# One accumulator for three value products in an attention-and-convolution layer, scaled and normalised by one VectorE operation

## The chip, the cores and the metric

The kernel runs on one core of a Trainium2 chip. The metric is the device time of one execution in microseconds (us), lower is better. Engines are named as in the profile: PE is TensorE (PEld its weight loads), DVE is VectorE, ACT is ScalarE, POOL is GpSimd, SP is SyncE, which issues most of the DMAs.

## The reference, cut to what matters

The input is a batch of 8 images of 32x32 positions and 768 channels. Each is normalised over groups of channels, projected to queries, keys and values, and the queries and keys are rotated by sine and cosine tables. Twelve heads of 64 channels attend over all 1024 positions, with a mask added to the scores:

```python
qk = jnp.einsum('bnld,bnmd->bnlm', qr, kr) + mask
attn = jax.nn.softmax(qk, axis=-1)
out = jnp.einsum('bnlm,bnmd->bnld', attn, vr)
out = jnp.swapaxes(out, 1, 2).reshape(B, H, W, -1) + lepe
return out @ wo.T + bo
```

`lepe` is a 5x5 depthwise convolution of the values. The result of the projection is added to the input.

## The kernel before, in words

**Steps.** Each of the 8 batches runs 6 steps, one per pair of heads (128 channels): a first, four inner ones in a loop, and a last, which also normalises the next image and is followed by the output projection (`after`). That makes 48 steps. One step holds 16 query tiles (two heads by eight tiles of 128 positions), and beside them it projects keys, queries and values for the next step (`project`, L701), rotates them (L847, L852 on DVE, L512 on POOL) and convolves (taps on ACT, L623, added on POOL, L540, and taps on DVE, L892). The order on each engine is written out by hand in a loop over `i` (0 to 20), and the engines meet through semaphores. Every engine takes its instructions in that order.

**A query tile.** PE computes the scores of tile `i` into `ps` (L736). DVE adds the mask and takes the negative maximum (L941). ACT takes the exponential with its row sum (L648), as `prob`. PE transposes `prob` into `pt` (L749), two tiles later (`LAG = 2`). ACT scales it by 4096 and rounds it to fp16, `pt_hi` (L608); DVE makes the remainder `pt_lo` (L900). Then PE multiplies by the values, one tile later still (`values`).

**Value products.** The values are also split into a high and a low fp16 part, side by side in `v_nat`. For each of the eight key tiles one matmul of 128 columns multiplies `pt_hi` with both parts (L758), into two blocks of 64 PSUM columns of `pv`; then eight matmuls of 64 columns multiply `pt_lo` with the high part alone (L761) into the first block.

**A group.** After every four query tiles `group(g)` turns `pv` into rows of the attention output, `o_nat`. ACT copies the first block, scaled by 1/4096, into `o_hi` (L613). DVE takes the reciprocal of the row sums (L908), adds the scaled second block to `o_hi` as `o_sum` (L909, which frees `pv` for PE's next values, by `s_osum`), and multiplies `o_sum` with the reciprocals, broadcast along the 64 columns, into `o_nat` (L913, `s_on`). There are 4 groups in each step, 192 in all; DVE and ACT have the group of tiles 4g to 4g+3 at `i = 4g + 7`, so groups 0 to 2 stand ahead of score tiles 7, 11 and 15, and group 3 comes at `i = 19`, after the last tile. In the next step PE turns `o_nat` (`turn_outputs`, L771).

**Order around the change.** On DVE a group is followed by L941 of tile `i`, then by the remainders of tile `i - 2`. L847 of the next step's keys comes at `i = 7`, L852 at `i = 8`, L856 at `i = 10`; for the queries at `i = 13`, 14 and 15. In the last step the keys' come 7 later. On ACT the group stands ahead of `pt_hi` of tile `i - 2`. In the last step ACT also rounds the normalised next image, which POOL makes (`apply`, L195), ahead of group 0 (`high`, L200).

Of the kernel before, what the change touches and what calls it, by code (L numbers as in the profile page):

```python
# [18 lines left out]
ALU, ACT = mybir.AluOpType, mybir.ActivationFunctionType  # L19
# [3 lines left out]
HD = C // NH  # L23
P = 128
# [3 lines left out]
NQ = 2 * NK  # L28
# [7 lines left out]
LAG = 2  # L36
# [3 lines left out]
P_SCALE = 4096.0  # L40
# [3 lines left out]
FREE = 1  # L44
# [263 lines left out]
def main(nc, g, xt, mask, gavg_in, out, w_scr):  # L308
    fp32, fp16 = FP32, FP16
    cols, sin_sb, cos_sb, sign, ident = g.cols, g.sin_sb, g.cos_sb, g.sign, g.ident  # L310
    wo_sb, xn, kq, kq_swap, v_sb, pj, s_const = g.wo_sb, g.xn, g.kq, g.kq_swap, g.v_sb, g.pj, g.s_const
    with ExitStack() as ctx:
        def sb(name, shape, dt):
            return ctx.enter_context(nc.sbuf_tensor(name, shape, dt))

        def pb(name, shape, dt):
            return ctx.enter_context(nc.psum_tensor(name, shape, dt))

        def sem(name):
            return ctx.enter_context(nc.semaphore(name))  # L320
# [12 lines left out]
        v_nat = sb("v_nat", [P, NK, 2, 2, HD], fp16)  # L333
# [4 lines left out]
        prob = sb("prob", [P, 3, L], fp32)  # L338
        pt_hi = sb("pt_hi", [P, 2, L], fp16)
        pt_lo = sb("pt_lo", [P, 2, L], fp16)  # L340
        o_hi = sb("o_hi", [P, 2, 4, HD], fp32)
        o_sum = sb("o_sum", [P, 4, HD], fp32)
        o_nat = sb("o_nat", [P, NK, P], fp32)

        v_pad = sb("v_pad", [P, PSIDE, PSIDE], fp32)
# [8 lines left out]

        ps = pb("ps", [P, 2, 2, HALF], fp32)
        pt = pb("pt", [P, 2, HALF], fp32)
        pv = pb("pv", [P, 4, 2, HD], fp32)

        s_ready = sem("s_ready")
        s_mask = [sem(f"s_mask{n}") for n in range(4)]  # L360
# [19 lines left out]
        s_min = sem("s_min")  # L380
# [2 lines left out]
        s_hi = sem("s_hi")  # L383
        s_lo = sem("s_lo")
        s_pv = sem("s_pv")
        s_ohi = sem("s_ohi")
        s_rec = sem("s_rec")
        s_osum = sem("s_osum")
        s_on = sem("s_on")
        s_dw = sem("s_dw")  # L390
        s_mul = sem("s_mul")
# [169 lines left out]
        def _(act):  # L561
# [40 lines left out]
            def step(t, b, j, jn, first, last):  # L602
                def high(i):
                    for h in range(2):
                        act.wait_ge(s_t, t * 2 * NQ + (2 * i + h + 1) + FREE)
                        if h == 0:
                            act.wait_ge(s_pv, t * NQ + max(i - 1, 0) + FREE)
                        nc.scalar.activation(pt_hi[:, i % 2, h * HALF:(h + 1) * HALF], pt[:, h, :], ACT.Copy,  # L608
                                             scale=P_SCALE).then_inc(s_hi, 1)

                def group(g):
                    act.wait_ge(s_pv, t * NQ + 4 * (g + 1) + FREE)
                    nc.scalar.activation(o_hi[:, g % 2], pv[:, :, 0, :], ACT.Copy,  # L613
                                         scale=1.0 / P_SCALE).then_inc(s_ohi, 1)

                def tap_products(k):
                    r, c = k // KS, k % KS
                    if k == 0:
                        act.wait_ge(s_cols, t + 1)
                        act.wait_ge(s_vpad, t + 1)  # L620

                    act.wait_ge(s_add, t * POOL_TAPS + (max(k - 2, 1) if k > 1 else 0) + FREE)
                    nc.scalar.activation(tap[:, k % 2].rearrange("p (r c) -> p r c", c=SIDE),  # L623
                                         v_pad[:, r:r + SIDE, c:c + SIDE], ACT.Identity, scale=dw_cols[:, k:k + 1],
                                         bias=dw_cols[:, COL_LB:COL_LB + 1] if k == 0 else 0.0).then_inc(s_mul, 1)

                def output_high(p, k):

                    act.wait_ge(s_ota, p * 2 + 2 + FREE)
                    nc.scalar.activation(o_split[:, k, 0, :], dw_all[:], ACT.Copy).then_inc(s_othi, 1)  # L630

                late = LATE if last else 0
                own_biases(t + 1, jn)
                for i in range(NQ + 5):
                    for a in range(6):
                        if i == 3 * a + 3 + late and not (last and a > 3):
                            copy_out(t + 1, a)
                    if i >= LAG + 5 and (i - LAG - 5) % 4 == 0:
                        group((i - LAG - 5) // 4)
                    for n in range(2):  # L640
                        if i == 9 + 6 * n + late and not (last and n == 1):
                            rotated_high(t + 1, n)
                    if LAG <= i < NQ + LAG:
                        high(i - LAG)
                    if i < NQ:
                        act.wait_ge(s_min, t * NQ + (i + 1) + FREE)
                        act.wait_ge(s_t, t * 2 * NQ + max(2 * (i - 2), 0) + FREE)
                        nc.scalar.activation(prob[:, i % 3, :], ps[:, i % 2].rearrange("p a n -> p (a n)"), ACT.Exp, scale=-1.0,  # L648
                                             bias=neg_max[:, i:i + 1], accum_out=rowsum[:, i:i + 1]).then_inc(s_exp, 1)
                    if i == 2 and not first:  # L650
                        output_high(t - 1, j - 1)
                    if i < 2:
                        tap_products(i)
                    elif last:
                        for k in {4: (2,), 8: (3,), 9: (4,), 10: (5,), 11: (6,), 12: (7,), 13: (8, 9), 14: (10,),
                                  15: (11,), 16: (12,), 17: (13,)}.get(i, ()):
                            tap_products(k)
                    elif 4 <= i < POOL_TAPS:
                        tap_products(i - 2)
                    elif i in (16, 17):  # L660
                        tap_products(POOL_TAPS - 18 + i)
                    if last and i == 2:
                        g.root(act, b + 1)
                    if last:
                        for c in {4: (0,), 5: (1, 2), 6: (3, 4), 7: (5,)}.get(i, ()):
                            g.high(act, b + 1, c)
                if last:
                    copy_out(t + 1, 4)
                    output_high(t, j)
                    copy_out(t + 1, 5)  # L670
                value_highs(t + 1)
                if last:
                    rotated_high(t + 1, 1)
                act.wait_ge(s_dw, t * DVE_TAPS + DVE_TAPS)
                pad(t)
# [13 lines left out]
        def _(pe):  # L689
# [33 lines left out]
            def step(t, b, j, jn, first, last):  # L723
# [28 lines left out]
                def values(i):  # L752
                    h, g = i // NK, i // 4
                    if i % 4 == 0:
                        pe.wait_ge(s_osum, t * 4 + g + FREE)
                    pe.wait_ge(s_lo, t * 2 * NQ + (2 * i + 2))
                    for k in range(NK):
                        nc.tensor.matmul(pv[:, i % 4].rearrange("p a c -> p (a c)"), pt_hi[:, i % 2, k * P:(k + 1) * P],  # L758
                                         v_nat[:, k, h].rearrange("p a c -> p (a c)"), start=(k == 0), stop=False)
                    for k in range(NK):  # L760
                        mm = nc.tensor.matmul(pv[:, i % 4, 0, :], pt_lo[:, i % 2, k * P:(k + 1) * P],  # L761
                                              v_nat[:, k, h, 0, :], start=False, stop=(k == NK - 1))
                    mm.then_inc(s_pv, 1)

                def turn_outputs(p):

                    pe.wait_ge(s_on, p * 4 + 4)
                    pe.wait_ge(s_lo, p * 2 * NQ + 2 * NQ)
                    for h in range(2):
                        for k in range(4):  # L770
                            mm = nc.tensor.transpose(pt[:, h, k * P:(k + 1) * P], o_nat[:, 4 * h + k, :], ident[:])  # L771
                        mm.then_inc(s_ot, 1)
# [60 lines left out]

        @block.vector
        def _(dve):
            for free in (s_min, s_res, s_pv, s_t, s_oev, s_ota, s_osum, s_exp, s_othi, s_otlo, s_stored, s_add):
                dve.sem_inc(free, FREE)
            nc.vector.memset(v_pad[:], 0.0).then_inc(s_ready, 1)
            dve.wait_ge(s_const, 16 * (NCONST + 1))
# [31 lines left out]
            def step(t, b, j, jn, first, last):  # L871
# [32 lines left out]
                def group(g):  # L904

                    h = g // 2
                    dve.wait_ge(s_ohi, t * 4 + (g + 1))
                    nc.vector.reciprocal(rowrec[:, 4 * g:4 * g + 4], rowsum[:, 4 * g:4 * g + 4]).then_inc(s_rec, 1)  # L908
                    nc.vector.scalar_tensor_tensor(o_sum[:], pv[:, :, 1, :], 1.0 / P_SCALE, o_hi[:, g % 2],  # L909
                                                   ALU.mult, ALU.add).then_inc(s_osum, 1)  # L910
                    dve.wait_ge(s_rec, t * 4 + (g + 1))
                    dve.wait_ge(s_osum, t * 4 + (g + 1) + FREE)
                    nc.vector.tensor_tensor(o_nat[:, 4 * (g % 2):4 * (g % 2) + 4, h * HD:(h + 1) * HD], o_sum[:],  # L913
                                            rowrec[:, 4 * g:4 * g + 4].unsqueeze(2).to_broadcast([P, 4, HD]),
                                            ALU.mult).then_inc(s_on, 1)

                def output_sum(p):

# [112 lines left out]
```

## Time and profile before

| | us |
|---|---|
| median of 3 runs | 4403.06 (4399.14 to 4404.91) |
| the profiled execution's own time | 4402.27 |
| its span | 4400.5 |
| PE busy, share | 3783.4, 86% |
| DVE busy, share | 3710.4, 84% |
| ACT busy, share | 3051.1, 69% |
| POOL busy, share | 2205.9, 50% |

The span runs from the first to the last instruction of one profiled execution. Matmuls are pipelined and their ends are modelled, so PE's busy share is not its share of full speed. The mean granted TensorE clock is 0.965 of full speed. An idle time in brackets names what ended it.

### The profile page before, as it was taken

The page shows a single profiled execution, that of the slowest core. Times are in us where ns is not written, and L with a number is a line of the kernel's source. Part 1 is how long each engine was busy: PE and PEld are TensorE (multiplying, and loading weights), DVE is VectorE, ACT ScalarE, POOL GpSimd, SP SyncE. Part 2 cuts the span into 40 slices and gives each one's busy share as a digit, 9 for nine tenths or more (in the row PEclk, how much of TensorE's full clock was granted, in tenths as well). Part 3 has the DMA queues.
Part 4 walks back from the last instruction along what each step waited for, and adds up shares of the span by engine and source line. Part 5 has one row for each costly group of instructions (what it writes and reads, how often), then busy time and mean ns, then how long its engine had stood idle before and what let it go on. Part 6 is the DMA issues. An engine that isn't in the chain of part 4 may idle for free.

```text
span 4400.5 us, 91852 instructions
## 1 busy us (share of the span) xinstructions
PE 3783.4 (86%) x29624; PEld 2372.6 (54%) x29624; DVE 3710.4 (84%) x5125; ACT 3051.1 (69%) x4764; POOL 2205.9 (50%) x972
## 2 busy tenths in 40 slices
PE   3989788888888879898898888898888888888987
PEld 1555545555455554555545555455545555455554
DVE  4999959999599995999869997699967999689994
ACT  3777747777477774777657776577756777477773
POOL 2555535555365553555535554356543655345553
PEclk9999999999999999999999999999999999999999
DMA  7545444544445445554455453554535455355553
GB/s 273 182 153 175 171 146 159 172 163 164 155 156 174 162 143 165 169 172 154 151 170 173 159 180 126 165 177 159 199 107 183 156 165 192 112 179 166 172 174 98
DMA packets 223040, 722.28 MB, mean 164 GB/s; under 512 B 31168, under 2 KB 31424, under 8 KB 218560
## 3 DMA queue, kind: packets, MB, share of 16 engines
q1 hardware_dynamic: 213952, 684.41, 47.1%
q0 software_dynamic: 8832, 34.61, 2.0%
q8 instruction: 143, 2.34, 0.2%
q14 instruction: 113, 0.93, 0.1%
HBM read 555.84 MB, written 34.60 MB: 134 GB/s over the span
## 4 chain that ended last, share of the span: by engine, by line
PE 32%; DVE 27%; issue 26%; ACT 7%; POOL 4%; DVEq 2%; ACTq 0%; DMA 0%; POOLq 0%; SPq 0%
PE pj L701 10%; PE ps L826 8%; DVE ps L941 7%; PE pt L749 6%; DVE pt_lo L900 6%; DVE dw L892 3%; DVE kq L852 3%; POOL dw_all L540 3%; PE pv L758 3%; PE ps L736 3%; ACT pt_hi L608 2%; DVE kq L847 2%; ACT tap L623 2%; PE pv L761 1%; DVE neg_max L941 1%
## 5 line engine op out<-in xcount | busy, mean ns | idle before, releaser
L540 POOL TENSOR_TENSOR dw_all<-dw_all,tap 128x1024 f32<-128x1024 f32 x576 | 1428.4, 2480 | 1091.6 <-ACT tap L623 1088.2
L701 PE MATMUL pj<-xraw,w_sb 128*128 128x512 f16 x5292 | 1339.7, 392 | 85.3 <-DMA w_sb<-w_scr 40.4
L648 ACT ACTIVATE prob<-ps,neg_max 128x1024 f32<-128x1024 f32 x768 | 859.4, 1119 | 609.6 <-DVE neg_max L941 600.6
L749 PE MATMUL pt<-ident,prob 128*128 128x128 f32 x6144 | 891.3, 286 | 399.1 <-DVE pt_lo L900 392.8
L900 DVE SCALAR_TENSOR_TENSOR pt_lo<-pt,pt_hi 128x512 f16<-128x512 f32 x1536 | 986.6, 682 | 178.3 <-ACT pt_hi L608 177.2
L749 PEld LDWEIGHTS pt<-ident,prob 128*128 128x128 f32 x6144 | 711.8, 145 | 665.0 <-DVE pt_lo L900 562.7
L941 DVE CUSTOM_DVE_ANT_0 ps<-ps,mask_sb 128x1024 f32<-128x1024 f32 x768 | 939.6, 1224 | 21.4 <-PE ps L736 17.8
L608 ACT ACTIVATE pt_hi<-pt 128x512 f16<-128x512 f32 x1536 | 837.3, 597 | 144.0 <-PE pt L749 138.9
L701 PEld LDWEIGHTS pj<-xraw,w_sb 128*128 128x128 f16 x5292 | 513.0, 101 | 601.4 <-issue 103.4
L623 ACT ACTIVATE tap<-v_pad,dw_cols 128x1024 f32<-128x1024 f32 x672 | 786.4, 1172 | 0.0
L892 DVE SCALAR_TENSOR_TENSOR dw<-v_pad,dw_cols,dw 128x1024 f32<-128x1024 f32 x480 | 635.4, 1324 | 1.7
L758 PE MATMUL pv<-v_nat,pt_hi 128*128 128x128 f16 x6144 | 491.2, 225 | 47.6 <-DVE o_sum L909 47.6
L758 PEld LDWEIGHTS pv<-v_nat,pt_hi 128*128 128x128 f16 x6144 | 419.1, 101 | 195.9 <-DVE o_sum L909 82.5
L736 PE MATMUL ps<-k_hihi,q_stack 128*128 128x512 f16 x1536 | 462.1, 383 | 48.8 <-issue 19.2
L736 PE MATMUL ps<-k_lolo,q_stack 128*128 128x512 f16 x1536 | 462.4, 383 | 0.0
L826 PE MATMUL ps<-o_split,wo_sb 128*128 128x512 f16 x1728 | 374.3, 379 | 0.0
L913 DVE TENSOR_TENSOR o_nat<-o_sum,rowrec 128x256 f32<-128x256 f32 x192 | 324.8, 1692 | 6.6
L761 PE MATMUL pv<-v_nat,pt_lo 128*128 128x64 f16 x6144 | 313.9, 196 | 0.0
L522 POOL TENSOR_TENSOR o_split<-dw_all,o_split 128x1024 f32 (+1 forms) x40 | 85.2, 2130 | 454.0 <-ACT o_split L630 454.0
L990 DVE TENSOR_TENSOR out_sb<-out_sb,x_res 128x512 f32<-128x512 f32 x96 | 66.5, 692 | 269.3 <-ACT out_sb L682 269.3
L512 POOL TENSOR_TENSOR kq_swap<-kq_swap,sin_sb 128x1024 f32<-128x1024 f32 x98 | 269.9, 2754 | 36.8 <-DMA kq_swap<-kq 36.8
L826 PEld LDWEIGHTS ps<-o_split,wo_sb 128*128 128x128 f16 x1728 | 169.1, 98 | 202.0
(74 smaller groups left out, 3172.8 us busy)
## 6 DMA issues: line engine op xcount, KB each, us to landing
mask_sb<-mask_in SPq DMA_DIRECT2D x768, 512.0 KB, 3.5
kq_swap<-kq SPq DMA_DIRECT2D x196, 256.0 KB, 2.4
w_sb<-w_scr SPq DMA_DIRECT2D x50, 768.0 KB, 4.5
xraw<-xt_in SPq DMA_DIRECT2D x18, 1536.0 KB, 11.9
k_hihi<-kq_hi SPq DMA_DIRECT2D x196, 128.0 KB, 2.3
k_lolo<-kq_lo SPq DMA_DIRECT2D x196, 128.0 KB, 2.4
x_res<-xt_in SPq DMA_DIRECT2D x96, 256.0 KB, 2.9
out_t<-out_sb POOLq DMA_DIRECT2D x96, 256.0 KB, 3.0
```

Source lines behind the costliest of these rows:

```text
L540: nc.gpsimd.tensor_tensor(dw_all[:], tap[:, 0] if k == 1 else dw_all[:], dw[:] if k == DW_AT else tap[:, n % 2], ALU.add).then_inc(s_add, 1)
L608: nc.scalar.activation(pt_hi[:, i % 2, h * HALF:(h + 1) * HALF], pt[:, h, :], ACT.Copy, scale=P_SCALE).then_inc(s_hi, 1)
L623: nc.scalar.activation(tap[:, k % 2].rearrange("p (r c) -> p r c", c=SIDE), v_pad[:, r:r + SIDE, c:c + SIDE], ACT.Identity, scale=dw_cols[ ...
L648: nc.scalar.activation(prob[:, i % 3, :], ps[:, i % 2].rearrange("p a n -> p (a n)"), ACT.Exp, scale=-1.0, bias=neg_max[:, i:i + 1], accum ...
L701: mm = nc.tensor.matmul(pj[:], w_sb[:, n, k, s, :], xn[:, k, m, h * HALF:(h + 1) * HALF], start=(y == 0), stop=(y == PER - 1))
L736: mm = nc.tensor.matmul(ps[:, i % 2, n, :], q_stack[:, h, q * P:(q + 1) * P], k_part[:, h, n * HALF:(n + 1) * HALF], start=(s == 0), stop= ...
L749: mm = nc.tensor.transpose(pt[:, h, k * P:(k + 1) * P], prob[:, i % 3, c:c + P], ident[:])
L758: nc.tensor.matmul(pv[:, i % 4].rearrange("p a c -> p (a c)"), pt_hi[:, i % 2, k * P:(k + 1) * P], v_nat[:, k, h].rearrange("p a c -> p (a ...
L826: mm = nc.tensor.matmul(ps[:, m % 2, h, :], wo_sb[:, k, s, m * P:(m + 1) * P], o_split[:, k, r, h * HALF:(h + 1) * HALF], start=(k == 0 an ...
L892: ins = nc.vector.scalar_tensor_tensor(image, src, dw_cols[:, w:w + 1], image, ALU.mult, ALU.add)
L900: nc.vector.scalar_tensor_tensor(pt_lo[:, i % 2, h * HALF:(h + 1) * HALF], pt[:, h, :], P_SCALE, pt_hi[:, i % 2, h * HALF:(h + 1) * HALF], ...
L941: nc.vector.tensor_tensor_reduce(out=ps[:, i % 2].rearrange("p a n -> p (a n)"), in0=ps[:, i % 2].rearrange("p a n -> p (a n)"), in1=mask_ ...
```

## The change

All three products of a query tile accumulate in the same 64 columns of `pv`, which is half as large. The matmul of 128 columns becomes two of 64, one for each part of the values, with the same weights, `pt_hi`, loaded for each. ACT's copy to `o_hi` and the buffers `o_hi` and `o_sum` go, with the semaphores `s_ohi` and `s_osum`. DVE takes the reciprocal, waits for it and for the group's last value product, and then one operation multiplies `pv` by 1/4096 and by the broadcast reciprocals, from PSUM into `o_nat`. PE's next group of values waits for that operation (`s_on`); the counts of `s_on` start at one (`FREE`).

```diff
-        pv = pb("pv", [P, 4, 2, HD], fp32)
+        pv = pb("pv", [P, 4, HD], fp32)
...
-                def group(g):
-                    act.wait_ge(s_pv, t * NQ + 4 * (g + 1) + FREE)
-                    nc.scalar.activation(o_hi[:, g % 2], pv[:, :, 0, :], ACT.Copy,
-                                         scale=1.0 / P_SCALE).then_inc(s_ohi, 1)
...
-                    if i >= LAG + 5 and (i - LAG - 5) % 4 == 0:
-                        group((i - LAG - 5) // 4)
...
                     if i % 4 == 0:
-                        pe.wait_ge(s_osum, t * 4 + g + FREE)
+                        pe.wait_ge(s_on, t * 4 + g + FREE)
                     pe.wait_ge(s_lo, t * 2 * NQ + (2 * i + 2))
                     for k in range(NK):
-                        nc.tensor.matmul(pv[:, i % 4].rearrange("p a c -> p (a c)"), pt_hi[:, i % 2, k * P:(k + 1) * P],
-                                         v_nat[:, k, h].rearrange("p a c -> p (a c)"), start=(k == 0), stop=False)
+                        for r in range(2):
+                            nc.tensor.matmul(pv[:, i % 4], pt_hi[:, i % 2, k * P:(k + 1) * P], v_nat[:, k, h, r, :],
+                                             start=(k == 0 and r == 0), stop=False)
                     for k in range(NK):
-                        mm = nc.tensor.matmul(pv[:, i % 4, 0, :], pt_lo[:, i % 2, k * P:(k + 1) * P],
+                        mm = nc.tensor.matmul(pv[:, i % 4], pt_lo[:, i % 2, k * P:(k + 1) * P],
                                               v_nat[:, k, h, 0, :], start=False, stop=(k == NK - 1))
...
                     h = g // 2
-                    dve.wait_ge(s_ohi, t * 4 + (g + 1))
                     nc.vector.reciprocal(rowrec[:, 4 * g:4 * g + 4], rowsum[:, 4 * g:4 * g + 4]).then_inc(s_rec, 1)
-                    nc.vector.scalar_tensor_tensor(o_sum[:], pv[:, :, 1, :], 1.0 / P_SCALE, o_hi[:, g % 2],
-                                                   ALU.mult, ALU.add).then_inc(s_osum, 1)
                     dve.wait_ge(s_rec, t * 4 + (g + 1))
-                    dve.wait_ge(s_osum, t * 4 + (g + 1) + FREE)
-                    nc.vector.tensor_tensor(o_nat[:, 4 * (g % 2):4 * (g % 2) + 4, h * HD:(h + 1) * HD], o_sum[:],
-                                            rowrec[:, 4 * g:4 * g + 4].unsqueeze(2).to_broadcast([P, 4, HD]),
-                                            ALU.mult).then_inc(s_on, 1)
+                    dve.wait_ge(s_pv, t * NQ + 4 * (g + 1) + FREE)
+                    nc.vector.scalar_tensor_tensor(o_nat[:, 4 * (g % 2):4 * (g % 2) + 4, h * HD:(h + 1) * HD], pv[:],
+                                                   1.0 / P_SCALE,
+                                                   rowrec[:, 4 * g:4 * g + 4].unsqueeze(2).to_broadcast([P, 4, HD]),
+                                                   ALU.mult, ALU.mult).then_inc(s_on, 1)
```

## Rows read from the trace of the kernel before

**Rows 1.** The page: the span and the busy time of each engine.

```profile
span 4400.5 us, 91852 instructions
...
PE 3783.4 (86%) x29624; PEld 2372.6 (54%) x29624; DVE 3710.4 (84%) x5125; ACT 3051.1 (69%) x4764; POOL 2205.9 (50%) x972
```

**Rows 2.** The list of waits: us in total, times, longest us.

```profile
PEld pt L749 <- DVE pt_lo L900: 562.7, 553, 4.0
...
PEld pv L758 <- DVE o_sum L909: 82.5, 85, 3.1
...
DVE rowrec L908 <- ACT o_hi L613: 56.8, 130, 2.5
```

**Rows 3.** Order of time, DVE, two inner steps: start us, us, then the idle time before.

```profile
1946.55 0.17 DVE L932 COPY dw_cols<-cols 128x30 f32 x1
...
2022.33 0.17 DVE L932 COPY dw_cols<-cols 128x30 f32 x1
...
2046.75 0.18 DVE L908 RECIPROCAL rowrec<-rowsum 128x4 f32<-128x4 f32 x1 [0.37 <-ACT o_hi L613]
...
2047.27 1.89 DVE L913 TENSOR_TENSOR o_nat<-o_sum,rowrec 128x256 f32<-128x256 f32 x1
...
2049.08 1.22 DVE L941 CUSTOM_DVE_ANT_0 ps<-ps,mask_sb 128x1024 f32<-128x1024 f32 x1
...
2051.43 1.21 DVE L847 TENSOR_TENSOR kq<-kq,cos_sb 128x1024 f32<-128x1024 f32 x1
...
2080.61 3.29 DVE L852 TENSOR_TENSOR kq<-kq,kq_swap 128x1024 f32<-128x1024 f32 x1
...
2097.63 0.84 DVE L913 TENSOR_TENSOR o_nat<-o_sum,rowrec 128x256 f32<-128x256 f32 x1
...
2099.59 0.17 DVE L932 COPY dw_cols<-cols 128x30 f32<-128x30 f32 x1
```

**Rows 4.** Order of time, PE matmuls, the same inner step.

```profile
2037.11 0.61 PE L758 MATMUL pv<-v_nat,pt_hi 128*128 128x128 f16 x8
...
2037.56 0.40 PE L761 MATMUL pv<-v_nat,pt_lo 128*128 128x64 f16 x8
...
2037.79 0.60 PE L736 MATMUL ps<-k_hihi,q_stack 128*128 128x512 f16 x2
...
2041.50 0.59 PE L736 MATMUL ps<-k_hihi,q_stack 128*128 128x512 f16 x2
...
2069.41 1.26 PE L749 MATMUL pt<-ident,prob 128*128 128x128 f32 x8 [1.94 <-DVE pt_lo L900]
...
2088.20 1.25 PE L749 MATMUL pt<-ident,prob 128*128 128x128 f32 x8 [2.98 <-DVE pt_lo L900]
```

**Rows 5.** Groups by line and shape: count | busy us, mean ns | idle before.

```profile
L913 DVE TENSOR_TENSOR o_nat<-o_sum,rowrec 128x256 f32<-128x256 f32 x192 | 324.8, 1692 | 6.6
...
L613 ACT ACTIVATE o_hi<-pv 128x256 f32<-128x256 f32 x192 | 73.8, 384 | 14.7 <-PE pv L761 14.7
```

**Rows 6.** Single lines: duration ns least/median/most, first and last start.

```profile
L913 DVE TENSOR_TENSOR o_nat<-o_sum,rowrec x192: 424/1883/2073, 133.5 to 4331.6; 128x256 f32<-128x256 f32 x192
...
L909 DVE SCALAR_TENSOR_TENSOR o_sum<-pv,o_hi x192: 386/394/400, 133.1 to 4331.2; 128x256 f32<-128x256 f32 x192
```

**Rows 7.** Order of time, POOL, around the first group of that step.

```profile
2046.52 2.35 POOL L540 TENSOR_TENSOR dw_all<-dw_all,tap 128x1024 f32<-128x1024 f32 x1 [1.33 <-ACT tap L623]
...
2048.83 2.54 POOL L512 TENSOR_TENSOR kq_swap<-kq_swap,sin_sb 128x1024 f32<-128x1024 f32 x1
```

**Rows 8.** Order of time, last step of a batch: DVE, ACT, PE.

```profile
2131.04 0.18 DVE L908 RECIPROCAL rowrec<-rowsum 128x4 f32<-128x4 f32 x1 [2.46 <-ACT o_hi L613]
...
2129.68 1.06 ACT L200 ACTIVATE xraw<-kq_swap 128x1024 f16<-128x1024 f32 x1 [2.16 <-POOL kq_swap L195]
...
2135.22 1.25 PE L749 MATMUL pt<-ident,prob 128*128 128x128 f32 x8 [1.92 <-DVE pt_lo L900]
```

**Rows 9.** A window of 4 us: busy us (instructions) by engine, PEclk, DMA, GB/s.

```profile
2089.00:2093.00 4.00, 4.00 (x27) 2.39 (x26) 2.07 (x3) 2.14 (x3) 1.78 (x1) 0.57 0.46 102
```

More of the change, by code:

```diff
@@ L340, in main @@
         pt_lo = sb("pt_lo", [P, 2, L], fp16)
-        o_hi = sb("o_hi", [P, 2, 4, HD], fp32)
-        o_sum = sb("o_sum", [P, 4, HD], fp32)
         o_nat = sb("o_nat", [P, NK, P], fp32)
@@ L385, in main @@
         s_pv = sem("s_pv")
-        s_ohi = sem("s_ohi")
         s_rec = sem("s_rec")
-        s_osum = sem("s_osum")
         s_on = sem("s_on")
@@ L765, in turn_outputs @@
                 def turn_outputs(p):
-                    pe.wait_ge(s_on, p * 4 + 4)
+                    pe.wait_ge(s_on, p * 4 + 4 + FREE)
                     pe.wait_ge(s_lo, p * 2 * NQ + 2 * NQ)
@@ L835, in _ @@
         def _(dve):
-            for free in (s_min, s_res, s_pv, s_t, s_oev, s_ota, s_osum, s_exp, s_othi, s_otlo, s_stored, s_add):
+            for free in (s_min, s_res, s_pv, s_t, s_oev, s_ota, s_on, s_exp, s_othi, s_otlo, s_stored, s_add):
                 dve.sem_inc(free, FREE)
```

## The prediction

> **What bounds the kernel now.** I read the page's first lines, then the list of waits, then one step in order of time on VectorE (DVE), GpSimd (POOL) and TensorE (PE).
>
> DVE is 84% busy and PE 86% [rows 1]. Neither share settles it, because PE's busy time is modelled. The list of waits says more [rows 2]: PE's weight loads wait 562.7 us in total for `pt_lo` of L900, a DVE result, and 82.5 us for `o_sum` of L909, another one. DVE itself waits 56.8 us for ACT's `o_hi`. So where PE idles, DVE is what is late.
>
> The order of time shows where. An inner step takes 77.26 us (2022.33 to 2099.59) or 75.78 us (1946.55 to 2022.33) [rows 3]; 48 steps make up most of the span. Within it, query tiles go by at 3.71 us with PE back to back (scores, transposes, a third of a projection, values). That lasts until a `group` comes. Then DVE waits 0.37 us for ACT, issues the reciprocal, the sum, and an `o_nat` multiply of 1.89 us, and the next score tile is read 2.33 us after the reciprocal began (2046.75 to 2049.08) [rows 3]. PE stands still soon after: 1.94 us at 2069.41 behind the second group, 2.98 us at 2088.20 behind the third [rows 4]. Groups 0, 1, 2 sit in the stream of tiles; group 3 sits at the step's end.
>
> Why is the multiply so slow? It averages 1692 ns [rows 5], with 424 ns at least and 1883 ns as the median, where the sum L909, with as many elements, takes 394 ns [rows 6]. POOL explains it [rows 7]: the multiply begins at 2047.27 while POOL's add runs from 2046.52 to 2048.87, and ends at 2049.16, some 0.29 us after that add. It reads two SBUF operands and waits for POOL's running instruction. L909 reads one operand from PSUM, runs beside the same adds, and never takes over 400 ns [rows 6]. L852 shows the same: 3.29 us instead of about 1.2 at 2080.61 [rows 3].
>
> **The change, part by part.**
>
> *VectorE.* Removed per group: the multiply L913 and the wait for ACT's `o_hi`. The new operation takes the place of L909: same 128x256 output, first operand in PSUM, second (`rowrec`) in SBUF, output in SBUF. I price it at L909's 394 ns. The lower bound is the same; the upper bound is L913's mean of 1692 ns, if it waited for POOL after all. L909's operand sources are the new one's, so I take 394. A broadcast second operand adds nothing that I can see: L913 has the same one and gets down to 424 ns. The reciprocal now ends in a wait of its own, about 0.2 us with its drain, since the next operation needs its result. The other wait, for the last value product, costs nothing: the score tile that follows in DVE's order is issued behind that product on PE. Reciprocal to next score tile thus falls from 2.33 to about 0.5 us, plus 0.2 to 0.4 us of wait for ACT gone: 2.1 to 2.3 us per group. Over all 192 groups DVE loses 324.8 + 56.8 us.
>
> *Not all of this reaches the end,* so I follow the inner step.
>
> Group 0. DVE would reach L847 (cos multiply, two SBUF operands) some 2.2 us earlier, at 2049.2 instead of 2051.43. But POOL's L512 runs from 2048.83 to 2051.37 and its place does not move, for it follows adds fed by ACT before this group [rows 7]. L847 would wait for it until 2051.2. What is late next is POOL's sine multiply. Gain: 0.2 us only.
>
> Group 1. DVE comes from L856, nothing with two SBUF operands follows closely, and the next score tile is ready. PE's wait of 1.94 us shrinks to about nothing, and the later taps, copies, swaps and POOL adds shift together. Gain: 2.05 us.
>
> Group 2. L852 ahead of it stays locked by POOL, shifted as a whole. After it DVE saves 2.2 us, and ScalarE's `pt_hi` then becomes ready only just in time. PE's wait of 2.98 us falls to about 1. Gain: 2.0 us.
>
> Group 3. The multiply at 2097.63 takes 0.84 us [rows 3], and `v_nat` lows follow it; ACT's highs and PE's next projection end soon after. Gain: 0.5 us.
>
> Sum: 0.2 + 2.05 + 2.0 + 0.5 = 4.75 us per first or inner step, 40 of them: 190 us.
>
> *The last step of each batch* has no L847 after its group 0, and a worse wait: DVE stands 2.46 us for `o_hi` at 2131.04 because ACT, in order, waits 2.16 us for POOL's `apply` ahead of it [rows 8]. Without that hop DVE starts the group at 2131.04 - 2.46 = 2128.6. Then `pt_hi`, still behind the same POOL wait, is late next: ACT's L200 ends at 2130.7, half of `pt_hi` (0.5 us) at 2131.2, half of `pt_lo` (0.65 us) at 2131.9. PE's next transposes start near 2132.0 instead of 2135.22: 3.2 us. Groups 1 and 2 give 2.1 us each as above; group 3 ends under PE's last projections and gives nothing. Sum 7.4 us, times 8: 59 us.
>
> *The clock.* After its wait in the third group PE runs at a granted 0.57 over 4 us [rows 9], the lower level (1.2 GHz) for most of it, which costs (1 - 0.57) x 4 = 1.7 us. Each inner step has about one such stretch, behind group 1 or group 2. With waits of 1 us or less in those places it may vanish. Bounds per step: 0 and 1.7; I take 0.85, times 40: 34 us; for the last steps 1 us, times 8: 8 us.
>
> *TensorE.* Eight matmuls of 128 columns become sixteen of 64, each with its weight load: 6144 more matmuls and loads. The trace has both sizes side by side [rows 4]: eight L758 take 2037.56 - 2037.11 = 0.45 us, eight L761 take 2037.79 - 2037.56 = 0.23 us (29 ns each, all into the same 64 columns, with their loads). Sixteen cost 0.46 to 0.47: 0.02 us more per tile, 15 us over 768 tiles. That is the lower bound; the upper is that a half costs what L758's 128 columns cost, 56 ns, which is 0.45 us more per tile. L761 is the same instruction in the same place, so I take the lower. About half falls on the path: 8 us. PE's new wait (`s_on` in place of `s_osum`) comes at the same instant as before, since the one operation ends about where L909 ended; behind it queue that tile's values and the next scores.
>
> The Trainium skill, "TensorE: Matmul & The Clock Gate", Back-to-back issue gap, sets a floor of about 25 ns per matmul up to 64 columns, or about 62 ns where the sequencer decodes in software. By the first the sum stays; by the second 24 matmuls would take 1.49 us per tile against 0.68, and the kernel would be slower by some 600 us before the gains. The 29 ns of L761 speak for the first, though only in runs of eight.
>
> *ScalarE* loses 192 x 384 ns of `o_hi` [rows 5]; ACT has waits enough in these places, so this is inside the sums above. No DMA, SP or POOL instruction is added or moved.
>
> **Sum.** 190 + 59 + 34 + 8 - 8 = 283 us. The profiled execution took 4402.27 us (span 4400.5), 0.8 below the median of 4403.06. 4402 - 283 = 4119; I say 4122.
>
> **Rivals.**
>
> A. *The forecast*, with the clock between its bounds. No clock back, all 15 us of PE on the path, last steps at 6 us: 190 + 48 - 15 = 223, so 4180. All clock back (1.7 x 40) and 11 us in the last steps: 190 + 68 + 88 = 346, so 4056. Own range 4056 to 4180. Chance 0.70.
>
> B. *POOL takes it back.* What I found behind group 0 may happen behind groups 1 or 2: an earlier DVE meets a POOL add that it used to miss. One of the 2 us gains lost in each of the 40 steps and in the last ones, no clock: 40 x 2.7 + 8 x 5 - 15 = 133, so 4269; with the clock's middle value, about 4230. For it: L847, L852 and L856 are spread through the step, and POOL is half busy [rows 1]. Against: POOL's adds follow ACT's taps, which shift with DVE. Chance 0.17.
>
> C. *The new operation waits for POOL as L913 did.* Then only L909 and the ACT hop go: 0.4 + 0.3 us at groups 1 and 2, some 2 us in the last step's group 0. 40 x 1.4 + 8 x 3.4 = 83, so 4320. Against it stands L909's 400 ns at most. Chance 0.04.
>
> D. *Slower: PE becomes the bound by its instruction rate.* If sixteen short matmuls in a row cost 56 ns each, a tile costs 0.45 us more, 7.2 us per step; PE is already back to back at 3.71 us between groups, so most of it counts: 768 x 0.45 = 346 against 275 gained, so about 4473. It decides from about 50 ns per short matmul. Against: L761's 29 ns. Chance 0.05.
>
> E. *Still faster:* DVE's whole 382 us return and the clock too, POOL's lock being missed at group 0: below 4050. Chance 0.04.
>
> **How the numbers follow.** The likeliest is A, 4122. The range takes A and most of B: 4050 to 4245, which leaves out E, C, D and a part of B, under 2 in 10. About 0.2% is what a measurement of this kernel can tell from no change. Faster: A, B, C, E, 0.93 after a little for what I overlooked; slower: D, 0.05; same: 0.02.
>
> **What would show it.** In the profile after: the new DVE operation at about 0.39 us with no spread; L847 behind group 0 near 3 us instead of 1.21; PE's waits for `pt_lo` about 200 us lower; eight L758 pairs of halves in 0.47 us; inner steps of about 71 us; fewer stretches at the lower clock. Wrong if the values of one tile take over 1 us on PE, if the new operation has L913's spread, or if L852 and L856 grow by what `o_nat` gave up.

## The result, and the profile after

The changed kernel takes 4147.41 us (median of 4 runs, 4146.49 to 4151.34) against 4401.1 us before: ratio 0.9426, 95% interval 0.9409 to 0.9442. The forecast was 4122 us, in a range of 4050 to 4245.

The page of the changed kernel, span and busy times:

```profile
span 4145.0 us, 103908 instructions
...
PE 3726.3 (90%) x35768; PEld 2352.3 (57%) x35768; DVE 3507.1 (85%) x4933; ACT 2989.2 (72%) x4572; POOL 2242.2 (54%) x972
```

The busy shares of PE and DVE rise a little [rows 1]: DVE's busy time fell by 203 us and PE's by 57, less than the span.

The new operation (L900) and the two rotations with two SBUF operands (L837, L842), then the same two rotations in the kernel before (count | busy us, mean ns | idle before). After:

```profile
L842 DVE TENSOR_TENSOR kq<-kq,kq_swap 128x1024 f32<-128x1024 f32 x98 | 214.7, 2191 | 4.9 <-POOL kq_swap L508 4.6
...
L837 DVE TENSOR_TENSOR kq<-kq,cos_sb 128x1024 f32<-128x1024 f32 x98 | 212.5, 2169 | 24.8 <-DMA kq_swap<-kq 24.7
...
L900 DVE SCALAR_TENSOR_TENSOR o_nat<-pv,rowrec 128x256 f32<-128x256 f32 x192 | 81.4, 424 | 10.8
```

Before:

```profile
L847 DVE TENSOR_TENSOR kq<-kq,cos_sb 128x1024 f32<-128x1024 f32 x98 | 169.0, 1725 | 19.0 <-DMA kq_swap<-kq 19.0
...
L852 DVE TENSOR_TENSOR kq<-kq,kq_swap 128x1024 f32<-128x1024 f32 x98 | 164.8, 1682 | 4.9 <-POOL kq_swap L512 4.6
```

The new operation takes 423 to 427 ns in its 192 instances, 30 ns over the price taken from L909; the multiply had 1692 ns in the mean [rows 5]. L909 (76 us) and L913 (325 us) together had 400 us, the new operation has 81: 319 us less. But the two rotations, L837 and L842 (L847 and L852 before), grow by 43.5 and 49.9 us. By place in the step: L837 of the keys, behind group 0, goes from 1.21 to 3.04 us in the inner steps, 74 us over the 40 first and inner steps, so that a part of the time that the multiply stood waiting for POOL is now spent there. L842 of the queries grows by 37 us, and L837 of the queries loses 30. L842 of the keys in the last steps grows by 13.

The list of waits after (us in total, times, longest us):

```profile
ACT prob L637 <- DVE neg_max L929: 367.9, 400, 5.7
...
PEld pt L738 <- DVE pt_lo L890: 341.9, 555, 4.0
...
PEld pv L748 <- DVE o_nat L900: 87.5, 102, 2.2
```

PE's weight loads wait 341.9 us for `pt_lo` instead of 562.7 [rows 2], 221 us less; the wait for the freed `pv` (87.5 us, on `o_nat`) stays. The mean granted clock of TensorE is 0.983 instead of 0.965:

```profile
core 0: 4145.0 us, clock 0.983
```

With two levels that is 2 x (1 - 0.983) x 4145 = 141 us at the lower one, against 2 x (1 - 0.965) x 4400 = 308 us.

An inner step after, DVE in order of time (start us, us, then the idle time before):

```profile
1912.42 0.17 DVE L920 COPY dw_cols<-cols 128x30 f32 x1
...
1936.63 0.17 DVE L897 RECIPROCAL rowrec<-rowsum 128x4 f32<-128x4 f32 x1
...
1936.83 0.42 DVE L900 SCALAR_TENSOR_TENSOR o_nat<-pv,rowrec 128x256 f32<-128x256 f32 x1
...
1937.19 1.23 DVE L929 CUSTOM_DVE_ANT_0 ps<-ps,mask_sb 128x1024 f32<-128x1024 f32 x1
...
1939.54 3.03 DVE L837 TENSOR_TENSOR kq<-kq,cos_sb 128x1024 f32<-128x1024 f32 x1
...
1968.57 3.30 DVE L842 TENSOR_TENSOR kq<-kq,kq_swap 128x1024 f32<-128x1024 f32 x1
...
1971.99 0.42 DVE L900 SCALAR_TENSOR_TENSOR o_nat<-pv,rowrec 128x256 f32<-128x256 f32 x1
...
1983.43 0.17 DVE L920 COPY dw_cols<-cols 128x30 f32<-128x30 f32 x1
```

PE in the same step:

```profile
1927.40 0.63 PE L748 MATMUL pv<-v_nat,pt_hi 128*128 128x64 f16 x16
...
1927.86 0.40 PE L751 MATMUL pv<-v_nat,pt_lo 128*128 128x64 f16 x8
...
1928.10 0.60 PE L725 MATMUL ps<-k_hihi,q_stack 128*128 128x512 f16 x2
...
1957.36 1.25 PE L738 MATMUL pt<-ident,prob 128*128 128x128 f32 x8
...
1974.24 1.25 PE L738 MATMUL pt<-ident,prob 128*128 128x128 f32 x8 [0.90 <-DVE pt_lo L890]
```

and POOL behind the first group:

```profile
1939.13 2.37 POOL L508 TENSOR_TENSOR kq_swap<-kq_swap,sin_sb 128x1024 f32<-128x1024 f32 x1
```

The step takes 71.01 us. From the reciprocal to the next score tile DVE takes 0.56 us instead of 2.33, and PE's sixteen halves take 0.46 us. After group 0, L837 starts at 1939.54, just behind POOL's L508 (1939.13, 2.37 us), and takes 3.03 us. Taking each time from its step's start, L847 ended at 30.31 us before [rows 3] and L837 ends at 30.15 now: 0.16 us are left of the 2 us that group 0 saves. PE's transposes behind group 1 come at 44.94 us instead of 47.08 [rows 4], those behind group 2 at 61.82 instead of 65.87: 2.14 and 4.05 us in all. At the step's end it is 6.25.

That step was a long one before. The kernel before has two kinds of inner steps: in 15 of the 32 (77.5 us in the mean) L852 of the queries waits for POOL, as in the step of 77.26 us [rows 3]; in the other 17 (75.9 us) L847 of the queries does, and L852 is short. The step of 75.78 us is of this second kind:

```profile
2001.80 3.05 DVE L847 TENSOR_TENSOR kq<-kq,cos_sb 128x1024 f32<-128x1024 f32 x1
...
2007.11 1.21 DVE L852 TENSOR_TENSOR kq<-kq,kq_swap 128x1024 f32<-128x1024 f32 x1
```

After the change all 32 are of the first kind (L842 of the queries at 3.3 us). In the mean over the 32, DVE reads the score tile behind group 1 earlier in the step by 2.19 us and the one behind group 2 by 4.08.

The mean lengths of the steps, from the starts of `dw_cols` on DVE, of all ten kernels (the eighth last step has no step behind it; us is the median time):

| kernel | first (8) | inner (32) | last, with `after` (7) | us | 
|---|---|---|---|---|
| before | 79.02 | 76.65 | 150.79 | 4401.1 |
| changed | 73.89 | 71.44 | 144.74 | 4147.4 |
| halves only | 78.89 | 76.53 | 151.04 | 4401.8 |
| two SBUF operands | 78.92 | 76.60 | 147.85 | 4377.0 |
| scalar hop back | 74.09 | 71.47 | 147.56 | 4166.8 |
| before, POOL yields twice | 75.37 | 73.33 | 150.51 | 4265.3 |
| POOL yields at three places | 72.51 | 70.64 | 144.80 | 4110.6 |
| one add yields | 72.48 | 70.47 | 146.16 | 4114.5 |
| two adds yield | 71.04 | 69.01 | 145.43 | 4048.6 |
| six yields | 71.05 | 69.09 | 145.35 | 4053.9 |

For the change itself: 8 x 5.13 + 32 x 5.21 + 8 x 6.05 = 256 us; the spans differ by 255.5.

The last step of a batch after, on DVE and on PE:

```profile
2012.36 0.17 DVE L897 RECIPROCAL rowrec<-rowsum 128x4 f32<-128x4 f32 x1
...
2016.32 2.91 DVE L204 TENSOR_TENSOR xraw<-kq_swap,xraw 128x1024 f16<-128x1024 f32 x2
...
2054.62 2.79 DVE L842 TENSOR_TENSOR kq<-kq,kq_swap 128x1024 f32<-128x1024 f32 x1
```

```profile
2015.88 1.24 PE L738 MATMUL pt<-ident,prob 128*128 128x128 f32 x8
...
2018.15 1.47 PE L690 MATMUL pj<-xraw,w_sb 128*128 128x512 f16 x6 [1.04 <-DVE xraw L204]
...
2059.76 1.25 PE L738 MATMUL pt<-ident,prob 128*128 128x128 f32 x8 [1.79 <-DVE pt_lo L890]
```

DVE's L204 pair and L852 (now L842) in a last step before:

```profile
2135.69 2.35 DVE L204 TENSOR_TENSOR xraw<-kq_swap,xraw 128x1024 f16<-128x1024 f32 x2
...
2177.42 1.21 DVE L852 TENSOR_TENSOR kq<-kq,kq_swap 128x1024 f32<-128x1024 f32 x1
```

Group 0 no longer waits for ScalarE (2012.36; 2.46 us before [rows 8]), and PE's next transposes start 32.45 us after the step's start instead of 35.63, 3.2 us earlier. But later DVE's L204 pair and L842 take 2.91 and 2.79 us, and PE waits 1.04 us for the one and 1.79 us for `pt_lo` behind the other. In the mean over the eight last steps, DVE reads the score tile behind group 0 earlier in the step by 4.25 us, the next tile by only 2.63, the one behind group 1 by 4.73 and the one behind group 2 by 6.63; the step ends 6.05 us earlier.

### The profile page after: what moved, and what is told of

Same layout as the page of the kernel before. It is cut to its first block, busy times and chain, and to the rows that moved or that the text cites. A ratio compares the mean times of both kernels' runs of the same rounds, so it can differ in the third digit from the quotient of the medians.

```text
span 4145.0 us, 103908 instructions
## 1 busy us (share of the span) xinstructions
PE 3726.3 (90%) x35768; PEld 2352.3 (57%) x35768; DVE 3507.1 (85%) x4933; ACT 2989.2 (72%) x4572; POOL 2242.2 (54%) x972
## 4 chain that ended last, share of the span: by engine, by line
PE 33%; DVE 30%; issue 27%; ACT 6%; DVEq 2%; DMA 1%; ACTq 0%; POOL 0%; SPq 0%; POOLq 0%
PE pj L690 10%; PE ps L816 9%; DVE pt_lo L890 7%; DVE dw L882 7%; PE pt L738 6%; DVE ps L929 6%; PE pv L748 3%; PE ps L725 3%; ACT pt_hi L604 2%; DVE kq L842 2%; DVE kq L837 2%; PE pv L751 1%; DVE kq_lo L846 1%; DVE neg_max L929 1%; ACT prob L637 1%
## 5 line engine op out<-in xcount | busy, mean ns | idle before, releaser
L536 POOL TENSOR_TENSOR dw_all<-dw_all,tap 128x1024 f32<-128x1024 f32 x576 | 1456.9, 2529 | 816.6 <-ACT tap L614 812.0
L690 PE MATMUL pj<-xraw,w_sb 128*128 128x512 f16 x5292 | 1307.9, 385 | 109.6 <-ACT kq L568 52.5
L738 PE MATMUL pt<-ident,prob 128*128 128x128 f32 x6144 | 875.1, 282 | 179.8 <-DVE pt_lo L890 177.9
L738 PEld LDWEIGHTS pt<-ident,prob 128*128 128x128 f32 x6144 | 699.0, 143 | 440.9 <-DVE pt_lo L890 341.9
L882 DVE SCALAR_TENSOR_TENSOR dw<-v_pad,dw_cols,dw 128x1024 f32<-128x1024 f32 x480 | 634.2, 1321 | 1.7
L748 PEld LDWEIGHTS pv<-v_nat,pt_hi 128*128 128x128 f16 x12288 | 463.4, 99 | 192.3 <-DVE o_nat L900 87.5
L748 PE MATMUL pv<-v_nat,pt_hi 128*128 128x64 f16 x12288 | 491.0, 194 | 50.8 <-DVE o_nat L900 50.8
L508 POOL TENSOR_TENSOR kq_swap<-kq_swap,sin_sb 128x1024 f32<-128x1024 f32 x98 | 281.6, 2874 | 37.6 <-DMA kq_swap<-kq 36.9
L546 POOL DMA_DIRECT2D out_t<-out_sb x96 | 52.4, 546 | 382.2 <-DVE out_sb L978 351.4
```

The costliest lines, as they stand in the source:

```text
L536: nc.gpsimd.tensor_tensor(dw_all[:], tap[:, 0] if k == 1 else dw_all[:], dw[:] if k == DW_AT else tap[:, n % 2], ALU.add).then_inc(s_add, 1)
L690: mm = nc.tensor.matmul(pj[:], w_sb[:, n, k, s, :], xn[:, k, m, h * HALF:(h + 1) * HALF], start=(y == 0), stop=(y == PER - 1))
L738: mm = nc.tensor.transpose(pt[:, h, k * P:(k + 1) * P], prob[:, i % 3, c:c + P], ident[:])
L748: nc.tensor.matmul(pv[:, i % 4], pt_hi[:, i % 2, k * P:(k + 1) * P], v_nat[:, k, h, r, :], start=(k == 0 and r == 0), stop=False)
L882: ins = nc.vector.scalar_tensor_tensor(image, src, dw_cols[:, w:w + 1], image, ALU.mult, ALU.add)
```

## The experiments

**The halves alone.** The kernel before, with the long value matmuls split, both blocks kept:

```diff
-   pv[:, i % 4] (128 columns) <- pt_hi x v_nat[:, k, h]   for each k
-   pv[:, i % 4, 0] <- pt_lo x v_nat[:, k, h, 0]           for each k
+   pv[:, i % 4, 0] <- pt_hi x v_nat[:, k, h, 0]           for each k
+   pv[:, i % 4, 0] <- pt_lo x v_nat[:, k, h, 0]           for each k
+   pv[:, i % 4, 1] <- pt_hi x v_nat[:, k, h, 1]           for each k
```

> The kernel before, with only the value products changed: each matmul of 128 columns is split into two of 64, in three runs of eight per tile, into the same two blocks as before. Theory (the halves cost next to nothing, 0.02 us per tile): between 4401 and 4416 us, the same as before. Rival (short matmuls with their weight loads cost what a long one costs, 56 ns): 0.45 us more per tile, between 4500 and 4750 us, and 24 matmuls of a tile take about 1.1 us on PE instead of 0.7.

Measured 4401.84 us, ratio 0.9998 (0.9989 to 1.0008). PE, one tile's three runs of eight and the scores after them:

```profile
2037.37 0.40 PE L758 MATMUL pv<-v_nat,pt_hi 128*128 128x64 f16 x8
...
2037.60 0.40 PE L761 MATMUL pv<-v_nat,pt_lo 128*128 128x64 f16 x8
...
2037.83 0.40 PE L764 MATMUL pv<-v_nat,pt_hi 128*128 128x64 f16 x8
...
2038.07 0.60 PE L736 MATMUL ps<-k_hihi,q_stack 128*128 128x512 f16 x2
```

Each run of eight starts 0.23 or 0.24 us after the one before, so a short matmul costs 29 ns with its weight load also in runs of 24. Rival D falls.

**Two SBUF operands again.** The changed kernel, with the one operation taken apart on DVE:

```diff
-   o_nat = (pv * 1/4096) * rowrec            # first operand in PSUM
+   o_sum = pv * 1/4096                       # PSUM to SBUF, frees pv
+   o_nat = o_sum * rowrec                    # both operands in SBUF
```

> The changed kernel, but DVE first copies the scaled sum from PSUM to SBUF and then multiplies there, so that the multiply has two SBUF operands again; ScalarE stays out of the group. Theory (most of the gain is the multiply that no longer waits for POOL's running instruction): the multiply averages 1.5 to 1.7 us again, inner steps are back at 75 to 76.5 us, 4340 to 4390 us. Rival (the gain is the wait for ScalarE and its work that went): 4150 to 4200 us.

Measured 4376.96 us, ratio 0.994 (0.9923 to 0.9956). The multiply (duration ns least/median/most):

```profile
L904 DVE TENSOR_TENSOR o_nat<-o_sum,rowrec x192: 424/2069/2390, 134.7 to 4307.0; 128x256 f32<-128x256 f32 x192
```

It is long again, 1892 ns in the mean (1692 before the change, 1.5 to 1.7 us expected), and inner steps are at 76.60 us, where they were before. So about 230 of the 254 us come from doing without this multiply of two SBUF operands. They contain the copy to SBUF that the run adds, 395 ns per group, 76 us in its own rows; how much of that lies on the path this run does not separate.

**The scalar hop back.** The changed kernel, with ScalarE's copy of the group (into a buffer that nothing reads) and DVE's wait for it:

```diff
+   act: wait s_pv; o_hi = pv * 1/4096 -> s_ohi     # at the old place
+   dve: wait s_ohi ahead of the reciprocal
```

> The changed kernel, with ScalarE copying the group to a buffer that nothing reads, at its old place, and DVE's group waiting for it as before. Theory (the hop to ScalarE costs some 0.3 us per group in the stream and 2.5 us in each last step): 4165 to 4200 us. Rival (the hop carries most of the gain): 4300 us or more.

Measured 4166.8 us, ratio 0.9458 (0.9442 to 0.9474). DVE in a last step:

```profile
2016.11 0.18 DVE L906 RECIPROCAL rowrec<-rowsum 128x4 f32<-128x4 f32 x1 [2.46 <-ACT o_hi L611]
...
2036.82 0.18 DVE L906 RECIPROCAL rowrec<-rowsum 128x4 f32<-128x4 f32 x1 [0.25 <-ACT o_hi L611]
```

The way through ScalarE (the hop) costs 19 us, nearly all of it in the last steps (147.56 against 144.74 us), where the 2.46 us are back. In inner steps it costs nothing (71.47 against 71.44): the 0.2 to 0.4 us per group that the forecast put on it there are covered. With the experiment before, the sum closes: 4401 to 4377 without the hop, 4377 to 4147 without the copy and the multiply of two SBUF operands.

**POOL yields, without the change.** The kernel before, two waits added on POOL in first and inner steps:

```diff
+   if k == 8 and not last:     pool.wait_ge(s_on, t * 4 + 2)   # group 1's multiply first
+   if k == DW_AT and not last: pool.wait_ge(s_on, t * 4 + 3)   # group 2's multiply first
```

> The kernel before, with two waits added on POOL in the first and inner steps and nothing else: the convolution add that ran into group 1's o_nat multiply waits until that multiply is done, and the add that ran into group 2's likewise. Theory (the multiply cost its time because it waited for POOL's instruction, at these two places on the path): the multiplies of groups 1 and 2 fall from 1.9 and 2.06 us to 0.4 or 0.5 us, inner steps from 76.6 to 72.5 to 74 us, 4230 to 4310 us. Rival (the gain of the change is that an operation, its operands and its waits are gone, and a held-back POOL only shifts the time): 4385 to 4410 us.

Measured 4265.25 us, ratio 0.9697 (0.9681 to 0.9713). The first three multiplies of an inner step on DVE (L913, 4 lines later here):

```profile
1984.52 1.89 DVE L917 TENSOR_TENSOR o_nat<-o_sum,rowrec 128x256 f32<-128x256 f32 x1
...
2002.99 0.42 DVE L917 TENSOR_TENSOR o_nat<-o_sum,rowrec 128x256 f32<-128x256 f32 x1
...
2020.17 0.43 DVE L917 TENSOR_TENSOR o_nat<-o_sum,rowrec 128x256 f32<-128x256 f32 x1
```

The same instruction with the same operands takes 0.42 us where POOL is held back, and 1.89 us at group 0, where it is not. No instruction is gone and two waits are added, yet 134 us are gained (4399.59 of the kernel before on the same chip, less 4265.25). So the multiply's time was a wait for POOL, and at groups 1 and 2 it lay on the path.

**POOL yields at three places, with the change.**

```diff
+   keys:          pool.wait_ge(s_rcos, ...) ahead of rotate_sin   # L837 first
+   keys, queries: pool.wait_ge(s_rot, ...) behind rotate_sin      # L842 first
```

> The changed kernel, with three waits added on POOL and nothing else: the sine multiply of the keys waits until DVE's cosine multiply is done, and the convolution add behind either sine multiply waits until DVE's rotation sum is done, so POOL lets DVE's two-operand instructions go first. Theory (DVE's remaining long instructions are waits for POOL, and DVE's lateness still sets PE's waits): the cosine multiply behind group 0 falls from 3.0 to 1.2 us, the rotation sum of the queries from 3.3 to 1.2 us, inner steps from 71.0 to 68 to 69 us, 4020 to 4080 us. Rival (after the change PE or ScalarE sets the pace, and those waits cost nothing): 4135 to 4155 us; or slower than that if POOL, held back, becomes late itself.

Measured 4110.64 us, ratio 0.9336 (0.932 to 0.9352): a gain of 37 us, less than expected, and between the two ranges. An inner step on DVE (lines here are 8 later):

```profile
1918.89 1.22 DVE L845 TENSOR_TENSOR kq<-kq,cos_sb 128x1024 f32<-128x1024 f32 x1
...
1927.67 3.35 DVE L890 SCALAR_TENSOR_TENSOR dw<-v_pad,dw_cols,dw 128x1024 f32<-128x1024 f32 x1
...
1948.08 1.23 DVE L850 TENSOR_TENSOR kq<-kq,kq_swap 128x1024 f32<-128x1024 f32 x1
...
1952.14 3.34 DVE L854 TENSOR_TENSOR kq_lo<-kq,kq_hi 128x1024 f16<-128x1024 f32 x1
```

The two rotations fall to 1.22 and 1.23 us, as expected; but a tap (3.35 us) and the remainder of the rotated queries (3.34 us), next in order with two SBUF operands, now meet POOL's delayed adds. In the last step nothing is gained (144.80 against 144.74 us):

```profile
2034.71 1.22 DVE L850 TENSOR_TENSOR kq<-kq,kq_swap 128x1024 f32<-128x1024 f32 x1
...
2049.34 1.29 DVE L919 TENSOR_TENSOR dw_all<-pt,dw_all 128x512 f32<-128x512 f32 x2 [4.11 <-POOL dw_all L544]
```

L850 is short there (1.22 us), but POOL is then late with its adds, and DVE's output sum waits 4.11 us for POOL, which it did not in the changed kernel.

**Which of the three, and one more place.** Only the queries' add yields; then also the add of DVE's own taps, until DVE's remainder of the queries (L850 in that run) is done; both in first and inner steps only.

```diff
+   if n == 1 and not last: pool.wait_ge(s_rot, (t + 1) * 2 + 2)           # both runs
+   if k == DW_AT and not last: pool.wait_ge(s_rlo, (t + 1) * 2 + 2)       # second run
```

> The changed kernel with one wait added on POOL, in the first and inner steps only: the add behind the queries' sine multiply waits until DVE's rotation sum of the queries is done. In the run with three such waits the waits for POOL came back at a tap and at the remainder of the rotated queries, and the last step gained nothing. Theory (what counts is the lock wait ahead of group 2; the one behind group 0 is covered): inner steps 70.5 to 70.9 us, 4108 to 4125 us, most of what the three waits gave. Rival (the gain of that run came from the keys' two waits): 4140 to 4150 us.

> As the one with the queries' add yielding, and the add of DVE's own taps on POOL waits also until DVE's remainder of the rotated queries is done, again not in the last step. Theory (the wait for POOL moves to the next DVE instruction with two SBUF operands, and is paid there unless that one is let through too): the remainder L854 of the queries falls from 3.3 to 1.2 us, inner steps 69.3 to 70.2 us, 4070 to 4100 us. Rival (by then PE or ScalarE sets the pace): the same as with one wait, 4105 to 4125 us.

Measured 4114.47 us, ratio 0.935 (0.9334 to 0.9366), and 4048.64 us, ratio 0.92 (0.9185 to 0.9216). With one yield the inner steps are at 70.47 us, as with three (70.64). The last steps, where nothing was added, are 1.4 us longer than in the changed kernel; why was not followed up. The remainder (L848 here), grouped over all steps, is long:

```profile
L848 DVE TENSOR_TENSOR kq_lo<-kq,kq_hi 128x1024 f16<-128x1024 f32 x98 | 228.3, 2330 | 13.0 <-ACT kq_hi L576 13.0
```

With the second it is short again (an inner step of that kernel, DVE; lines there are 4 later than in the changed kernel):

```profile
1861.18 0.17 DVE L924 COPY dw_cols<-cols 128x30 f32 x1
...
1888.30 3.04 DVE L841 TENSOR_TENSOR kq<-kq,cos_sb 128x1024 f32<-128x1024 f32 x1
...
1917.34 1.23 DVE L846 TENSOR_TENSOR kq<-kq,kq_swap 128x1024 f32<-128x1024 f32 x1
...
1921.40 1.22 DVE L850 TENSOR_TENSOR kq_lo<-kq,kq_hi 128x1024 f16<-128x1024 f32 x1
...
1930.13 0.17 DVE L924 COPY dw_cols<-cols 128x30 f32<-128x30 f32 x1
```

L841 behind group 0 keeps its 3.04 us, and the step falls to 68.95 us. This kernel beats the changed one and the one with a single wait, and takes 2.4% off the changed one (4048.64 / 4147.41 = 0.976). It was below the expected 4070: the inner steps fell to 69.01 us, a little under the stated 69.3 to 70.2.

**Six yields.** As that, and POOL also lets L837, L842 of the keys, the tap of tile 9 and the remainder of the keys go first (lines of the changed kernel).

```diff
+   waits on s_rcos, s_rot (keys), s_dw at k == 6, s_rlo at k == 7
```

> The changed kernel with POOL yielding at six places of the first and inner steps: the keys' sine multiply and the four convolution adds that would meet a DVE instruction with two SBUF operands (rotation sums, the tap of tile 9, both remainders) wait for it. Theory (each lock wait that is closed is a gain as long as POOL has slack, and POOL is half idle): no such DVE instruction over 2 us in the inner steps, steps of 68.5 to 69.5 us, 4040 to 4080 us. Rival (POOL, held back six times, is late for the taps and the output sum): 4100 us or more, with DVE or ScalarE waiting for POOL's add.

Measured 4053.9 us, ratio 0.9213 (0.9198 to 0.9229): no more than with two. The taps, grouped, take 1501 ns in the mean instead of 1321 in the changed kernel (its L882 is L892 here):

```profile
L892 DVE SCALAR_TENSOR_TENSOR dw<-v_pad,dw_cols,dw 128x1024 f32<-128x1024 f32 x480 | 720.6, 1501 | 1.7
```

So a DVE tap meets an add again: one in each of the 32 inner steps takes 3.34 us. The time and the steps (69.09 us) lie where the theory put them, but its reason does not hold: a long DVE instruction is left, and six yields gain nothing over two. The rival, 4100 us or more, does not hold either: DVE has no new wait for POOL's add, and ScalarE waits for it 7 us in all.

## Why the prediction was right, and where its terms were off

*The bound and the mechanism.* DVE's multiply, waiting for POOL's running instruction, set a great part of PE's idle times. Holding POOL back in the kernel before shows it alone, at two of the four groups (-134 us); putting the copy and the multiply of two SBUF operands back shows it together with the copy's own time (+230 us).

The Trainium skill, "SBUF — State Buffer", Who interferes with whom, says that a DVE instruction with two SBUF inputs contends with a GpSimd instruction that reads SBUF, over ports that the two share under an exclusive lock, and that a DVE instruction with at most one SBUF input, outside the modes that use both ports, does not contend. The trace agrees: 423 to 427 ns with the first operand in PSUM, a median of 2069 ns with both in SBUF, 0.42 us with POOL held back.

*The new operation*: priced at 394 ns, measured 424 almost without spread. Right in kind, 30 ns short; L913's least, the same 424, was the nearer row, with the same broadcast operand and the same output. What costs the 30 ns no run separates.

*Inner steps.* Group 0: 0.2 us forecast, 0.16 measured, and L837 is at 3.03 us behind POOL's L508 as described. Groups 0 to 1: 2.25 and 2.14; up to group 2: 4.25 and 4.05. Clock and group 3: 0.85 + 0.5 forecast, 2.2 in the step shown, which before had a stretch at the lower level and after has none; in the mean over the inner steps 5.21 less 4.08 leaves 1.13 for both. What is lost by the lower clock, as (1 - granted clock) x time, fell from about 1.9 to about 0.3 us per inner step, more than the 0.85 forecast; how the two share the 1.13 no run separates. With PE's share the forecast was 217 us for the 40 steps, the measurement 8 x 5.13 + 32 x 5.21 = 208.

That one size for all 40 steps came so near is in part luck. The forecast follows the step of 77.26 us, and its "L852 ahead of it stays locked by POOL" holds only for that kind. The 15 inner steps of that kind were 6.1 us longer than a step after the change, the 17 others 4.4; the forecast, 5.4 with PE's share, lies between, near the mean of 5.21. One of its signs of being wrong showed in part: L852 grew by 49.9 us, though 37 of these stand against the 30 that the queries' L847 lost.

*The hop to ScalarE*, inside those sums at 0.2 to 0.4 us per group, is worth nothing in inner steps and 2.8 us in each last step.

*PE's halves*: forecast 15 us at most, measured none that can be told from zero.

*The last steps* are the term that was mis-sized: 7.4 + 1 us each forecast, 6.05 measured, 8 times. Groups 1 and 2 gave 2.1 and 1.9 us, as forecast (from 2.63 to 4.73, and from 4.71 at the tile ahead of group 2 to 6.63). What failed is the assumption that each gain is kept. Group 0 gave its 3.2 us at PE's next transposes, but DVE, earlier, then meets POOL at the L204 pair (2.91 instead of 2.35 us), and 2.63 are left at the next tile. Behind group 2 it meets POOL at L842 (2.79 instead of 1.21), where 6.63 become 6.05, and the 1 us put down for the clock does not show in the step's length. So rival B's mechanism held in the last steps, at these two places; they are read from the rows, and no run has the L204 pair apart. Letting L842 go first there did not bring the time back, as POOL was then late for the output sum; what else could be gained in the last step was not tried.

Of the 27 us between the forecast sum of 283 and the 256 measured, some 17 are those of the last steps, 8 x (8.4 - 0.2 for PE's halves - 6.05) = 17, and some 9 those of the first and inner steps, 217 less 208.

In rival D the gains to set against 346 us are 291 (the sum of 283 without PE's 8), not 275, so its time would be some 4457 us instead of 4473.

## What to carry to other kernels

When a VectorE instruction takes much longer than its twin of the same size, compare its least and its median duration, and look at what GpSimd runs at that moment: here the work that took 1.7 us in the mean with both operands in SBUF took 0.42 with one in PSUM. The time saved can be taken back by the same wait elsewhere: follow VectorE to its next instruction with two SBUF operands and see whether that one now meets GpSimd. A wait put on the engine that has slack can be worth more than an instruction removed elsewhere (two waits on GpSimd gave 134 us, ScalarE's copy taken out 19 to 24), but only at the few places that lie on the path.

## What the runs showed of the hardware that was not expected

The waits for POOL move rather than vanish: with the two long ones of an inner step closed (3.04 and 3.29 us), two new ones of the same length (3.34 and 3.35 us) opened at later instructions with two SBUF operands, a `scalar_tensor_tensor` as well as a `tensor_tensor`. And PE, with shorter idle times, was at the lower clock for 141 us instead of 308. As (1 - granted clock) x time that is 84 us less lost, against 42 in the forecast's sum, though only a part of it showed in the steps' lengths.
